# Attention product in float32 over two column halves, and row maxima from leading float16 halves in three row tiles

## The diff under test

V is stored and loaded as float32 with 32 columns of ones behind its 32 columns, 64 columns in all. The exponential is multiplied in float32 as ScalarE writes it: the even block of a step into PSUM partitions 0 to 63, the odd block into 64 to 127. The split into two parts is gone, on GpSimd and on VectorE, and so are V's parts and the K differences in the token phase. The two halves of the output and of the sums are added in the last head's normalisation. The row search takes the leading float16 halves of Q and K alone (32 rows, held three times at partitions 0, 32 and 64), in matmuls of up to 512 columns that go to the three copies in turn, and VectorE reduces each bank from PSUM. The maxima of the diagonal blocks are searched as before. A slot's order on TensorE becomes both scores, all search matmuls, both product matmuls.

```diff
-PAIR_WIDTH = 2 * (QT // P)
+CHUNK_BLOCKS = QT // P
...
-        v_sb = [sb(f"v_sb{k}", [P, NB, P], BF16) for k in (0, 1)]
+        v_sb = [sb(f"v_sb{k}", [P, NB, 2 * D], F32) for k in (0, 1)]
+        zeros = sb("zeros", [P, 2 * D], F32)
-        kd_sb = [sb(f"kd_sb{k}", [P, T // 2], F16) for k in (0, 1)]
+        q_rep = sb("q_rep", [BANKS * D, T], F16)
+        k_rep = sb("k_rep", [BANKS * D, T], F16)
...
             if paired:
-                (r,), width = rows, blocks * P // 2
-                odd = k_sb[b][0:ROWS, j * P:(j + blocks) * P]\
-                    .rearrange("p (j two q) -> p j two q", two=2, q=P)[:, :, 1, :]
-                mm = nc.tensor.matmul(bank[:, 0:width].rearrange("p (j q) -> p j q", q=P),
-                                      q_sb[b][0:ROWS, r * P:(r + 1) * P], odd, start=True, stop=True)
+                (r,), group = rows, slice(c % BANKS * D, (c % BANKS + 1) * D)
+                mm = nc.tensor.matmul(bank[:, 0:blocks * P], q_rep[group, r * P:(r + 1) * P],
+                                      k_rep[group, j * P:(j + blocks) * P], start=True, stop=True)
...
-        def act_search(act, base, c):
-            ...
-            nc.scalar.activation(excess[:, n % 2, 0:width], bank_of(base, c, True)[:, 0:width], ACT.Relu)\
-                .then_inc(excess_ready, 1)
...
-                ins = nc.vector.tensor_tensor_reduce(excess[:, n % 2, 0:width], excess[:, n % 2, 0:width],
-                                                     bank[:, 0:width], 1.0, MASKED, ALU.add, ALU.max,
-                                                     row_max[:, rows[0], j // PAIR_WIDTH:j // PAIR_WIDTH + 1])
+                ins = nc.vector.reduce_max(row_max[:, rows[0], j // CHUNK_BLOCKS:j // CHUNK_BLOCKS + 1],
+                                           bank[:, 0:blocks * P], AX.X)
...
-                    pe.wait_ge(low_pool, it * NIT + (n + 1))
-                    if width_of(n) > split_of(n, last):
-                        pe.wait_ge(low_dve, it * NDVE + (dve_before(n, last) + 1))
-                for part in (0, 1):
-                    rhs = (probs_high[:, n % NP_BUF, col:col + width, 1] if part == 0
-                           else probs_low[:, n % NP_BUF, col:col + width])
-                    mm = nc.tensor.matmul(out_ps[tile % 2][:, q0:QT], v_sb[s][:, j, :], rhs,
-                                          start=(j == 0 and part == 0),
-                                          stop=(j == TB * (i + 1) - 1 and part == 1))
+                    pe.wait_ge(exp_done, it * (2 * NIT) + (2 * n + 2))
+                cleared = i == 0 and j == 1
+                if cleared:
+                    nc.tensor.matmul(bank[rows, :], zeros[:, :], probs[:, n % NP_BUF, 0:QT],
+                                     start=True, stop=False)
+                mm = nc.tensor.matmul(bank[rows, q0:QT], v_sb[s][:, j, :],
+                                      probs[:, n % NP_BUF, col:col + width],
+                                      start=(j == x and not cleared), stop=(j >= TB * (i + 1) - 2))
```

More of the change, by code:

```diff
@@ L191, in _ @@
                 for b in range(TB):
-                    sp.wait_ge(v_low, t * TB + (b + 1))
+                    sp.wait_ge(v_ready, t * TB + (b + 1))
                     sp.dma_start(scratch["v"][bass.ds(t * QT + b * P, P), :, :],
-                                 v_parts[:, b % 2, :, :, :].rearrange("p h k d -> p h (k d)"))\
+                                 v_rows[:, b % 2, :, :, :].rearrange("p h k d -> p h (k d)"))\
                         .then_inc(v_saved[b % 2], 16)
-                    if b % 2 == 1:
-                        sp.wait_ge(kd_ready, t * CC + (b + 1))
-                        for part in (0, 1):
[L200 to L204, removed]
             for k in (0, 1):
@@ L228, in _ @@
                                            bass.bass_isa.ReduceOp.max).then_inc(peak_all, 1)
[L230 to L253, removed]
             for n in range(1, NPRE, 2):
@@ L257, in _ @@
                 nc.gpsimd.tensor_copy(slab_target(n), stage8[:, n % 2, :]).then_inc(wide_pool, 1)
-                for c in {CC - 1: (0,), CC + 1: (1,), NPRE - 1: (2, 3)}.get(n, ()):
-                    block_differences(0, c, first=True)
                 if n == 2 * CC + 1:
@@ L264, in _ @@
                                                    bass.bass_isa.ReduceOp.max).then_inc(peak_all, 1)
-            with pool.Fori(1, NT) as t:
-                for c in range(CC):
-                    block_differences(t, c)
         @block.tensor
@@ L396, in tile @@
                     act.wait_ge(qk_saved[n % 2], t * (NQK // 2 * 32) + (n // 2 + 1) * 32)
[L398 to L401, removed]
                     nc.scalar.activation(qk_part[:, n % 2, 0, :], acc[n % 2][:, :], ACT.Copy,
@@ L408, in tile @@
                     act.wait_ge(v_saved[b % 2], t * (TB // 2 * 16) + (b // 2 + 1) * 16)
[L409 to L413, removed]
+                    nc.scalar.activation(v_rows[:, b % 2, :, 0, :], by_head(acc[b % 2][:, :]),
+                                         ACT.Copy, scale=factor[:, 1:2]).then_inc(v_ready, 1)
                     if first:
@@ L713, in max_chunks @@
         paired = r // 2 * 2
-        for j in range(0, paired, PAIR_WIDTH):
-            chunks.append(([r], j, min(PAIR_WIDTH, paired - j), True))
+        for j in range(0, paired, CHUNK_BLOCKS):
+            chunks.append(([r], j, min(CHUNK_BLOCKS, paired - j), True))
         if r % (2 * TB) == 2 * TB - 2:
@@ L727 @@
 NCHUNK = len(CHUNKS)
[L728 to L733, removed]
 BANKS = 3
-MAXIMA = NB // PAIR_WIDTH + 1
+MAXIMA = NB // CHUNK_BLOCKS + 1
 FIRST_SLOT = 4
@@ L740 @@
 NP_BUF = 6
-PACE = 1.9
-LOADS = 9 * 16
+LOADS = 6 * 16
+COPIES = 2 * BANKS * 16
 RING = 2
@@ L770, in chunks_at @@
     return [c for c in range(NCHUNK) if CHUNK_SLOT[c] == slot]
[L773 to L793, removed]
 EARLY = H - 2
@@ L864, in attention_phase @@
         out_ps = [ctx.enter_context(nc.psum_tensor(f"out_ps{n}", [P, QT], F32)) for n in (0, 1)]
-        probs_high = probs[:, :, :].rearrange("p b q -> p (b q)").bitcast(BF16)\
-            .rearrange("p (b q two) -> p b q two", b=NP_BUF, two=2)
         filled = sem("filled")
         qk_loaded = [sem("qk_loaded0"), sem("qk_loaded1")]
+        rep_loaded = sem("rep_loaded")
         v_loaded = [sem("v_loaded0"), sem("v_loaded1")]
@@ L897, in attention_phase @@
         parts_added = sem("parts_added")
-        out_step = sem("out_step")
+        sums_added = sem("sums_added")
         attn_ready = sem("attn_ready")
@@ L906, in attention_phase, with bank_of @@
         block = ctx.enter_context(nc.Block())
-        def bank_of(base, c, diff):
+        def bank_of(base, c):
             banks = search + scores if base is first else search
-            return banks[HALF_AT[c, diff] % len(banks)]
-        def wait_bank(pe, base, c, diff):
-            before = HALF_AT[c, diff] - (2 * BANKS if base is first else BANKS)
-            if before >= 0:
-                last, was_diff = HALVES[before]
-                if was_diff:
-                    pe.wait_ge(excess_ready, base["paired"] + (paired_before(last) + 1))
-                else:
-                    pe.wait_ge(search_used, base["chunk"] + (last + 1))
@@ L924, in pe_search_diff, with pe_search @@
-        def pe_search_diff(pe, base, b, c):
-            (r,), j, blocks, _ = CHUNKS[c]
+            return banks[c % len(banks)]
+        def pe_search(pe, base, b, c):
+            rows, j, blocks, paired = CHUNKS[c]
+            bank = bank_of(base, c)
             if c == 0:
                 pe.wait_ge(qk_loaded[b], base["loads"][b])
+                pe.wait_ge(rep_loaded, base["copies"])
                 if base is not first:
                     pe.wait_ge(shift_ready, base["head"])
-            wait_bank(pe, base, c, True)
-            width = blocks * P // 2
-            nc.tensor.matmul(bank_of(base, c, True)[:, 0:width], q_sb[b][0:ROWS, r * P:(r + 1) * P],
-                             kd_sb[b][0:ROWS, j * P // 2:j * P // 2 + width], start=True, stop=True)\
-                .then_inc(diff_ready, 1)
@@ L936, in pe_search @@
-        def pe_search(pe, base, b, c):
-            rows, j, blocks, paired = CHUNKS[c]
-            bank = bank_of(base, c, False)
-            wait_bank(pe, base, c, False)
-            if paired:
-                (r,), width = rows, blocks * P // 2
-                odd = k_sb[b][0:ROWS, j * P:(j + blocks) * P]\
-                    .rearrange("p (j two q) -> p j two q", two=2, q=P)[:, :, 1, :]
-                mm = nc.tensor.matmul(bank[:, 0:width].rearrange("p (j q) -> p j q", q=P),
-                                      q_sb[b][0:ROWS, r * P:(r + 1) * P], odd, start=True, stop=True)
+            before = c - (2 * BANKS if base is first else BANKS)
@@ L953, in pe_search @@
             mm.then_inc(search_ready, 1)
-        def act_search(act, base, c):
-            width, n = CHUNKS[c][2] * P // 2, paired_before(c)
```

(126 more changed lines are left out.)

64 lines of the change are left out of this document (16 added, 48 removed).

## What the kernel has to compute

```python
x = L0_attn_x                                   # (1, 4096, 512) float32
xn = _layernorm(x, axis=-1)
x = x + attn(xn, W_attn, W_proj, w_std, w_rec) + ffn(xn, gate_w, up_w, down_w, scales)

# attn: Qf, Kf are the projected queries and keys with per-head weights
scores = einsum('bhqd,bhkd->bhqk', Qf, Kf) / sqrt(32)
scores = where(tril(ones((T, T))), scores, -inf)
out = einsum('bhqk,bhkd->bhqd', softmax(scores), V)
out = einsum('btc,oc->bto', out.reshape(B, T, C), W_proj)
```

## The kernel as it stood

| what | us |
|---|---|
| median of two runs | 3,277.67 |
| span of the profiled execution | 3,279.2 |
| PE busy | 2,923.6 (89%) |
| VectorE busy | 2,325.6 (71%) |
| ScalarE busy | 2,030.0 (62%) |
| GpSimd busy | 1,497.7 (46%) |

### Profiler output for the unedited kernel

One profiled execution on the slowest core, in us unless ns is written; L12 is line 12 of the kernel. 1 busy time (PEld: TensorE's weight loads), 2 busy tenths in 40 slices (PEclk: granted clock), 3 DMA queues, 4 the chain that ended last, 5 costly groups with the idle time before them and its releaser, 6 DMA issues.

```text
span 3279.2 us, 62192 instructions
## 1 busy us (share of the span) xinstructions
PE 2923.6 (89%) x14736; PEld 1361.9 (42%) x14736; DVE 2325.6 (71%) x5560; ACT 2030.0 (62%) x3998; POOL 1497.7 (46%) x1369
## 2 busy tenths in 40 slices
PE   4899999999689989999998998999999898996776
PEld 1344444444234444444444444444444444442322
DVE  6643333443578879788897887988889788896664
ACT  4432222233368778777787877878778787785332
POOL 1111111011046556655565655666566565565452
PEclk9999999999789999999999999999999999998788
DMA  7111110111401120211202112021120202203553
GB/s 257 61 58 58 58 54 26 42 51 58 87 14 33 36 55 15 57 33 36 55 14 58 29 40 55 14 58 26 44 55 14 58 23 46 57 16 98 162 157 131
DMA packets 154728, 188.42 MB, mean 57 GB/s; under 512 B 75182, under 2 KB 99758, under 8 KB 151310
## 3 DMA queue, kind: packets, MB, share of 16 engines
q1 hardware_dynamic: 149470, 171.60, 19.1%
q10 hardware_dynamic: 4912, 12.87, 1.2%
HBM read 104.36 MB, written 79.95 MB: 56 GB/s over the span
## 4 chain that ended last, share of the span: by engine, by line
PE 50%; issue 11%; DVE 4%; DMA 3%; ACT 3%; POOL 2%; SPq 1%; DVEq 1%; ACTq 0%; POOLq 0%
PE out_ps L1113 23%; PE scores L1086 10%; PE search L932 6%; PE search L944 5%; DMA kd_sb<-kd_scratch 2%; ACT probs L1271 2%; POOL probs_low L1047 1%; PE search L949 1%; PE search L1161 1%; DVE probs_low L1201 1%; ACT excess L963 1%; PE search L951 1%; DVE row_max L979 1%; PE scores L1090 1%; DVE row_max L975 1%
## 5 line engine op out<-in xcount | busy, mean ns | idle before, releaser
L1047 POOL TENSOR_TENSOR probs_low<-probs 128x544 f16<-128x544 f32 (+14 forms) x1152 | 1318.6, 1153 | 915.4 <-ACT probs L1271 691.0
L1271 ACT ACTIVATE probs<-scores 128x512 f32<-128x512 f32 (+3 forms) x2304 | 1291.2, 574 | 400.8 <-PE scores L1086 287.4
L1201 DVE TENSOR_TENSOR probs_low<-probs 128x608 f16<-128x608 f32 (+5 forms) x1144 | 1113.5, 978 | 124.2 <-ACT probs L1271 85.5
L1113 PE MATMUL out_ps<-probs,v_sb 128*128 128x512 bf16 (+3 forms) x2304 | 868.3, 377 | 74.0 <-POOL probs_low L1047 46.8
L1086 PE MATMUL scores<-q_sb,k_sb 97*128 97x512 f16 (+3 forms) x2304 | 847.9, 369 | 34.7 <-issue 30.9
L1113 PE MATMUL out_ps<-probs_low,v_sb 128*128 128x512 f16 (+3 forms) x2304 | 843.7, 366 | 0.0
L975 DVE CUSTOM_DVE_ANT_0 excess<-excess,search 128x384 f32<-128x384 f32 (+3 forms) x1117 | 655.2, 592 | 105.8 <-PE search L944 61.2
L963 ACT ACTIVATE excess<-search 128x128 f32<-128x128 f32 (+2 forms) x1115 | 598.0, 537 | 106.1 <-PE search L932 90.6
L932 PE MATMUL search<-kd_sb,q_sb 96*128 96x128 f16 (+2 forms) x1115 | 390.6, 350 | 106.7 <-DMA kd_sb<-kd_scratch 60.0
L944 PE MATMUL search<-k_sb,q_sb 96*128 96x384 f16 (+3 forms) x1117 | 389.2, 348 | 8.6 <-ACT excess L963 3.6
L1113 PEld LDWEIGHTS out_ps<-probs,v_sb 128*128 128x128 bf16 x2304 | 227.5, 99 | 295.5 <-POOL probs_low L1047 61.9
(11 more groups left out here) (142 smaller groups left out, 2200.8 us busy)
## 6 DMA issues: line engine op xcount, KB each, us to landing
out_scratch<-out_sb SPq DMA_DIRECT2D x120, 256.0 KB
parts<-out_scratch SPq DMA_DIRECT2D x32, 768.0 KB
qk_scratch<-qk_part SPq DMA_DIRECT2D x128, 128.0 KB, 2.0
v_scratch<-v_parts SPq DMA_DIRECT2D x32, 512.0 KB, 2.6
v_sb<-v_scratch SPq DMA_DIRECT2D x16, 1024.0 KB, 11.5
q_sb<-qk_scratch SPq DMA_DIRECT2D x48, 256.0 KB, 4.4
k_sb<-qk_scratch SPq DMA_DIRECT2D x48, 256.0 KB, 6.2
x_sb<-in_x SPq DMA_DIRECT2D x8, 1024.0 KB, 14.7
```

Of the source, the lines that this page charges most:

```text
L1047: nc.gpsimd.tensor_tensor(probs_low[:, n % NP_BUF, 0:width], probs[:, n % NP_BUF, 0:width], probs_high[:, n % NP_BUF, 0:width, 1], ALU.sub ...
L1113: mm = nc.tensor.matmul(out_ps[tile % 2][:, q0:QT], v_sb[s][:, j, :], rhs, start=(j == 0 and part == 0), stop=(j == TB * (i + 1) - 1 and p ...
L1201: nc.vector.tensor_tensor(probs_low[:, n % NP_BUF, split:total], probs[:, n % NP_BUF, split:total], probs_high[:, n % NP_BUF, split:total, 1],
L1271: nc.scalar.activation(probs[:, n % NP_BUF, col:col + width], scores[m % BANKS][:, 0:width], ACT.Exp, scale=EXP_SCALE).then_inc(exp_done, 1)
```

## On the chip

Slower: a run takes 3.0% more time than it did.

The changed kernel takes 3,377.97 us (median of two runs, 3,377.57 to 3,378.36) against 3,277.67 us before: a ratio of 1.030, 95% interval 1.027 to 1.033. The profiled execution spans 3,375.8 us.

The account below looks back on a forecast made before the run. The prediction took TensorE to bound the kernel: 3,278 - 290 (search) - 80 (waits) + 25 (first search) + 115 (turns) = 3,050 us, with the product unchanged; range 2,880 to 3,750 us.

Parts of the forecast that it names:

- TensorE bounds the kernel and the other engines will not: Whole step: TensorE's side decides; neither VectorE, some 1.1 us, nor ScalarE, 1.15 plus output copies, bounds 1.7 us.
- the search falls from 0.4 to 0.15 us a step: Search matmuls on TensorE: three row tiles can run side by side, saving 290 us in all.
- the float32 product costs what the four 16-bit matmuls did: Product on TensorE, each step: two float32 matmuls cost 0.88 us, as the four matmuls before; no change.
- two ways: Float32 product: two matmuls in a row, or two halves side by side at half that pace; 0.88 us either way.
- The way to a slower kernel that I named: Product on TensorE: float32 halves overlap only in part, 1.3 instead of 0.88 us, 480 us more, about 3,530 us.
- the slower part of the range: Whole kernel: times up to 3,750 us; slower by over 2% had chance 0.41.
- the turns between three array shapes cost 0.1 us a step: TensorE, each step: 0.1 us held back for all turns together, 115 us, with no row pricing them.
- the waits: Waits in TensorE's steps, 0.2 us each before: shorter ones give some 80 us back.
- the first search: Start of the kernel: the first search, bound by VectorE at 76 us, adds about 25 us.

## Afterwards

### Why the prediction was wrong

**The main cause.** The kernel got slower because TensorE, which bounds it, now changes the shape of its array two or three times in every step, at about 0.1 us each. The scores use the full array, the search 32-row tiles, the product 64-column halves; a turn is a change from one of them to another. Turns are read directly. Two scores hold the queue for 0.53 us in front of a 32-row search and 0.43 us when the search has their own shape. Four 16-bit matmuls of the full array cost 0.91 us, the float32 pair 1.01 with the turn behind it. A float32 matmul of the same width, the clearing one with zeros, costs 0.91 where the same half works on behind it. Of the 72 steps of a head 62 have a search (mostly three turns) and 10 have none (two). The trace has about 220 turns a head, at 0.091 to 0.098 us each: some 21 us a head, and 310 us in 15 heads. In the kernel before there are two a head.

Two comparisons confirm it. Moving the search between the two scores, which adds one turn to a searched step and nothing else, cost 102 us (3,480 us); about 80 us are left when the longer time at half clock is taken off. With an untiled search, replacing the float32 product by 16-bit matmuls of the full array took 228 us away, and with a tiled search, where one turn fewer goes, 152 us. A change of number type alone costs nothing: in the token phase of the kernel before the last float32 transpose ahead of a bfloat16 matmul takes 0.109 us of the queue, as the ones before it do, and all of them use the full array.

**The Trainium skill on it.** The page "TensorEngine Tiling (Array Packing)", section "Tiling Modes" (Key Properties), says that a change of tiling mode drains the engine while different tiles run in parallel. The trace agrees with both: 0.1 us at each change, and two or three row tiles for the price of one matmul. What the 0.1 us are made of no run separates. The records of the kernel with the 16-bit product and the tiled search show this much: behind a 512-column matmul of the same shape the next weight load starts in most cases about 0.22 us ahead of its matmul, at a turn only with it, and a weight load lasts 0.09 to 0.10 us. So the turn may be a weight load that nothing hides any more; that is argued from these records, not shown.

**That TensorE bounds the kernel and the other engines will not: right.** VectorE needs 304 of 500 us and ScalarE 266 after the change. The idle time on TensorE fell from 10.0 to 6.1 us a head, 58 us over 15 heads; 80 us were forecast.

**That the search falls from 0.4 to 0.15 us a step, 290 us in all, because row tiles run side by side: right mechanism, mis-sized.** Without the turn behind it, the search went from 27.7 to about 15.6 us a head (21.8 less 62 x 0.1), 0.22 instead of 0.15 us a step: some 180 us. The term was too large because a group of row tiles costs one whole 512-column matmul, 0.22 us, and a searched step has mostly one to three of them, on average 2.1 (and 0.2 groups for the diagonal), not always three.

**That the float32 product costs what the four 16-bit matmuls did: nearly right.** The prediction left two ways to it open: cheap matmuls one after another, or dear ones side by side. It is the second. The float32 transposes of the kernel before, from which the price was taken, were no guide: they cost 0.85 ns a column, the product 1.7. That both ways came to 0.88 us is luck in part. Taken out of a step, one half costs 1.01 us with its turn, and both together cost 1.01 us; the halves overlap completely. The way to a slower kernel that I named, overlap only in part at 3,530 us, did not happen; the slower part of the range rested on it, and the kernel got slower for another reason. With the halves forced apart the kernel took 4,389 us. The product did grow by 11.8 us a head: about 7 us are its turn back (72 x 0.1), 0.9 us the clearing matmul. About 2 us are the diagonal steps: with the halves side by side the wider one sets the price, and the last step of a tile (256 and 128 columns) costs 0.58 us with its turn, where the 16-bit form costs 0.35. The rest, some 2 us, is 0.91 us for a full step where four matmuls cost about 0.88 before.

**That the turns between three array shapes cost 0.1 us a step, 115 us in all: this is the step that failed.** The prediction had no row for their price and held back 0.1 us for all turns of a step together. A single one costs that, and a step has two or three: 0.2 to 0.3 us where I had put 0.1. The turns took some 310 us, so the term was 195 us too small, three fifths of the miss of 328 us (3,378 against 3,050). The search is another 110, the product some 75, the waits 22; the first search (9), the tail (34) and the scores and masks (25) went the other way.

**First search and tail.** The first head's maxima came 16 us later, 25 were forecast. The part behind the last head's maxima became 34 us shorter, which I had not counted.

**The sum again, with measured terms for 15 heads:** turns +310, search -180, waits -58, the product without its turns (2 + 2 + 0.9 us a head) +75, scores and masks without theirs -25 (1.7 us a head less than before, for which I know no cause); this makes +122 where 114.5 was measured. With +16 in front and -34 behind, the measured difference is 97 us. One thing was not isolated: the stretch at half clock after each head's wait for loads lasts about 10.2 us after the change and mostly 6.8 before. At half speed that is up to 1.7 us a head, inside the other terms. No run took it away.

### What to carry to other kernels

When a step mixes matmuls on different tilings of the array, count the changes of shape around the loop, the one back to the start included, and charge each one before any gain: here 0.1 us each took 310 us, more than the search and the waits had saved. Here tiles pay only in groups long enough for their turns; row tiles that halved a 0.44 us group gained 35 us (about 60 at equal clock) where the product turned the array anyway, and lost 41 us where nothing else did. And freeing three other engines brought at most their share of the bound engine's idle time, which could be read before: 10 us a head.

### What the runs showed of the hardware

- Two float32 matmuls in the two column halves of the array overlap entirely: 1.01 us for one of 512 columns and 1.01 us for two. Each is recorded as two matmuls.
- A float32 half costs 1.7 ns a column and 0.15 us on top (512, 256 and 128 columns: 1.01, 0.58 and 0.36 us), the turn back to the full array included. Two side by side equal four 16-bit matmuls of the full array, 0.91 us.
- One, two and three matmuls in row tiles of 32 rows and 512 columns cost the same, 0.32 us with the turn behind them.
- Matmuls over 96, 97 and 128 rows of the full array follow each other without a turn, and so do float32 transposes and bfloat16 matmuls: in the kernel with the untiled search and the 16-bit product two scores cost 0.43 us and two search matmuls 0.44.
- A slot's turn is charged, from start to start, to the last matmul of the old shape: the scores looked dearer, though nothing in them had changed.
